# Two-part attention: the first part's products of values by probabilities between the limits' products and the fourth score

## The chip, the cores and the metric

The kernel runs on one core of one Trainium2 chip. The metric is the device time of one execution in microseconds. A core has a matrix engine (TensorE, PE in the rows; its weight loads are listed apart as PEld), a vector engine (VectorE, DVE), a scalar engine (ScalarE, ACT), a general engine (GpSimd, POOL) and a queue for transfers (SyncE, SP). Each engine works through its own instructions in order, and the engines wait for one another through semaphores.

## The reference

A decoder of four layers, each with three sublayers (attention or scan, cross-attention, feed-forward), on `x` of 8 batch rows by 128 tokens by 256 features. After each sublayer the input is added and the sum is normalised. The change concerns one sublayer, the cross-attention of layer 1:

```python
def _L1_xattn_ref(x, y, Wq, bq, ...):
    y_dca, y_main = y[:, -DCA:, :], y[:, :-DCA, :]          # 16 and 112 context tokens
    ...
    q = _ln((x @ Wq + bq).reshape(b, s1, H, HD), qn_w, qn_b)  # 16 heads of 16 features
    ...
    ctx     = _attn(qT, k, v)          # softmax over the 112 tokens
    ctx_dca = _attn(qT, k_dca, v_dca)  # a softmax of its own over the 16
    ctx = ctx + DCA_WEIGHT * ctx_dca
    return ctx @ Wo + bo
```

So each head has two softmaxes over two parts of the same 128 context tokens, and their results are added.

## The kernel before

The program is one long sequence of blocks, one or more for each sublayer. `attend` is the inner part of all five attentions that are built with it. It is written by hand: each engine has its own function in a block, and the order of its instructions is the order of the code. Four of its five uses have one part (`np_ == 1`); the use in `two_part_attention` has two (`np_ == 2`), and there one unit is one batch row with all its 16 heads, so that there are 8 units, 0 to 7.

What happens to one unit `u`:

- *scores* (`score`, line 770): four groups `r` of products of queries by masked keys, each into one of two PSUM banks in turn (groups 0 and 2 share one bank, 1 and 3 the other). VectorE takes the maximum of each head and part from the bank (`row_maximum`, line 915), and only then may the bank be written again. So score 3 waits for the maximum of group 1.
- *limits*: after the fourth maximum VectorE splits the maxima into two bfloat16 pieces (lines 932 and 933). TensorE turns them (`turn_limits`, line 779), ScalarE copies them out (line 874).
- *exponents*: TensorE makes the scores again, transposed (`exponent`, line 789), into four banks, and adds the turned limits to them by products with a matrix of zeros and ones (`limit`, line 801). ScalarE takes the exponential of the four banks (line 883), which gives `PT`.
- *reads* (`read`, line 817): products of values by probabilities, 16 for each part, part `k` into bank `6 + k`. The values have a column of ones, which gives the softmax's sum. ScalarE copies each part out (`copy_read`, line 869).
- *turned reads* (`turn_read`, line 827): TensorE transposes the two copies back into banks 6 and 7. VectorE divides by the sums and adds the parts (`out`, lines 898, 904, 909). Its last instruction signals `out_ready`, and only then may the banks 6 and 7 be written by the reads of the next unit.

TensorE's loop runs over trips `u`. In trip `u` it turns the limits of unit `u`, makes the four scores of unit `u + 1`, the turned reads of `u - 2`, the exponents and limits' products of unit `u`, and the reads of unit `u - 1`. VectorE in its trip `u` takes the maximum of group 0, then does `out(u - 3)`, then the other three maxima and the pieces, and then a share of work for a later sublayer, the rounding of ternary weights (`beside`, lines 1497 to 1500): one instruction in trips 0, 2 and 4, two in trips 1, 3 and 5, none in 6 and 7. The reads wait like this:

```python
pe.wait_ge(s.probs_ready.sem, s.probs_ready.at(2 * u + 1))
if u: ...  pe.wait_ge(s.out_ready.sem, s.out_ready.at(u - 1))
```

After the last trip come a barrier and the block that multiplies by `Wo` and normalises.

Of the kernel before, what the change touches and what calls it, by code (L numbers as in the profile page):

```python
# [423 lines left out]
def hold_clock(p, bank, times):  # L424

    for _ in range(times):
        p.nc.tensor.matmul(bank[:, :], p.c16("ident"), p.c16("after_row"), start=True, stop=True)  # L427
# [255 lines left out]
def attend(p, QT, KT, V, O, heads, causal=False, parts=((0, P),), beside=None):  # L683
# [9 lines left out]
    U = B * per_b  # L693
    np_ = len(parts)
# [4 lines left out]
    with ExitStack() as ctx, nc.Block(no_gpsimd_drain=True) as block:  # L699
# [20 lines left out]
        @block.sync  # L720
        def _(sync):
            sync.dma_start(pick_bits[:, :], p.dram["pick"][:, (np_ - 1) * 4 * P:np_ * 4 * P]).then_inc(s.loaded.up(16), 16)
# [31 lines left out]
        @block.tensor  # L754
        def _(pe):
            def score(u, r):
                b, c0 = u // per_b, (u % per_b) * span

                if r == 0:
                    pe.wait_ge(s.operands_ready.sem, s.operands_ready.at(b * DC + c0 + span - 1))  # L760
                    if u:
                        pe.wait_ge(s.negmax_ready.sem, s.negmax_ready.at(4 * (u - 1) + 2))
                elif r == 1:
                    if u:
                        pe.wait_ge(s.limitsT_ready.sem, s.limitsT_ready.at(u - 1))
                else:
                    pe.wait_ge(s.negmax_ready.sem, s.negmax_ready.at(4 * u + r - 2))
                n = per_row * P
                for k in range(span):
                    ins = nc.tensor.matmul(score_bank(r)[:, k * n:(k + 1) * n], QR[group(r), b % 2, c0 + k, :],  # L770
                                           K1[group(r), b % 2, c0 + k, :, :].rearrange("p h k -> p (h k)"), start=(k == 0),
                                           stop=(k == span - 1 and not causal))
                if causal:
                    ins = nc.tensor.matmul(score_bank(r)[:, :], p.c16("ident"), p.c16("after_row"), start=False, stop=True)
                ins.then_inc(s.scores_ready.up(), 1)

            def turn_limits(u):
                pe.wait_ge(s.limits_ready.sem, s.limits_ready.at(u))
                nc.tensor.transpose(turned, pieces[:, u % 2, :], p.c16("ident")).then_inc(s.limitsT_psum.up(), 1)

            def exponent(u):
                b, c0 = u // per_b, (u % per_b) * span
                pe.wait_ge(s.masked_ready.sem, s.masked_ready.at(b * DC + c0 + span - 1))
                if u:
                    pe.wait_ge(s.probs_ready.sem, s.probs_ready.at(2 * (u - 1) + 1))
                n = per_row * P
                for k in range(span):
                    for r in range(4):
                        nc.tensor.matmul(exponents[r][:, k * n:(k + 1) * n], KT[group(r), c0 + k, b * P:(b + 1) * P],  # L789
                                         Q1[group(r), b % 2, c0 + k, :, :].rearrange("p h q -> p (h q)"), start=(k == 0), stop=False)  # L790
                if causal:
                    for r in range(4):
                        nc.tensor.matmul(exponents[r][:, :], p.c16("ident"), p.c16("before_row"), start=False, stop=False)

            def limit(u):

                pe.wait_ge(s.limitsT_ready.sem, s.limitsT_ready.at(u))
                for slot in range(4):
                    cols = slice(slot * P, (slot + 1) * P)
                    for r in range(4):  # L800
                        ins = nc.tensor.matmul(exponents[r][:, cols], pick_rows[group(r), cols], piecesT[group(r), u % 2, :],  # L801
                                               start=False, stop=(slot == 3))
                ins.then_inc(s.exponents_ready.up(), 1)

            def read(u):
                b = u // per_b
                pe.wait_ge(s.probs_ready.sem, s.probs_ready.at(2 * u + 1))
                if u:
                    if np_ == 1:
                        pe.wait_ge(s.read_copied.sem, s.read_copied.at(u - 1))  # L810
                    else:
                        pe.wait_ge(s.out_ready.sem, s.out_ready.at(u - 1))
                for k in range(np_):
                    for slot in range(4):
                        for r in range(4):
                            at = (head_of(u, r, slot) * np_ + k) * (hd + 1)
                            ins = nc.tensor.matmul(raw_bank(k)[group(r), slot * P:(slot + 1) * P], V[:, b, at:at + 32], PT[:, u % 2, r, slot, :],  # L817
                                                   start=True, stop=True)
                    ins.then_inc(s.read_psum.up(), 1)

            def turn_read(u):
                pe.wait_ge(s.read_copied.sem, s.read_copied.at(np_ * u + np_ - 1))
                if np_ == 1 and u:
                    pe.wait_ge(s.out_ready.sem, s.out_ready.at(u - 1))
                for k in range(np_):
                    for slot in range(4):
                        ins = nc.tensor.transpose(turned_bank(k)[:, slot * P:(slot + 1) * P], heads_read[:, u % 2, k, slot, :], p.c("ident"))
                ins.then_inc(s.read_turned.up(), 1)

            for r in range(4):  # L830
                if r % 2 == 0:
                    hold_clock(p, bank[7], (6, 0, 4)[r])
                score(0, r)
            hold_clock(p, bank[7], 5)
            pe.wait_ge(s.loaded.sem, s.loaded.at(15))
            for u in range(U + 2):
                more, here = u + 1 < U, u < U
                if here:
                    turn_limits(u)
                if more:  # L840
                    score(u + 1, 0)
                if u >= 2 and np_ == 2:
                    turn_read(u - 2)
                if more:
                    score(u + 1, 1)
                if here:
                    exponent(u)
                if more:
                    score(u + 1, 2)
                if here:  # L850
                    limit(u)
                if more:
                    score(u + 1, 3)
                if u >= 2 and np_ == 1:
                    turn_read(u - 2)
                if 1 <= u <= U:
                    read(u - 1)
                if u == U:
                    hold_clock(p, bank[2], 4)

# [2268 lines left out]
```

## Time and profile before

| | |
|---|---|
| median of 3 runs | 1826.9 us (1826.01 to 1831.19) |
| the profiled execution | 1825.41 us, span of the profile 1823.5 us |
| busy in the span | PE 1544.6 us (85%), PEld 1117.9 (61%), DVE 1315.6 (72%), ACT 826.5 (45%), POOL 461.4 (25%) |
| two-part `attend` | from 953.5 us (first product) to 1019.9 us (last addition of `out`), one trip about 6.7 us |

Times in the rows are microseconds from the start of the span. A row of the timeline gives start, duration, engine, line, operation, output and inputs, the count of instructions merged, and in brackets the idle time of the engine just before it with what ended it. A product in 32-bit floats is recorded as two matrix instructions, so the 32 products of a unit's reads stand as 64.

### The profile page before, as it was taken

The numbers are of one execution on the slowest core, as the hardware profiler recorded it, in microseconds if no ns is written. First come the engines' busy times: TensorE is split into PE (matmuls) and PEld (weight loads), VectorE is DVE, ScalarE is ACT, GpSimd is POOL, SyncE is SP. The second block draws the span as 40 slices with busy tenths as digits, with TensorE's granted clock in tenths as the row PEclk, the third lists the DMA queues.
The fourth block names the chain that finished last, engine by engine and source line by source line (L and its number), as shares of the span: only waits on it lengthen the run. The fifth ranks groups of instructions, "written<-read, shape, count | busy, mean of one in ns | idle before, by whom it ended". The sixth has DMA issues, their size and how long they took to land. (4 is left out here: it accounts for less than half of the span.)

```text
span 1823.5 us, 30128 instructions
## 1 busy us (share of the span) xinstructions
PE 1544.6 (85%) x11018; PEld 1117.9 (61%) x11070; DVE 1315.6 (72%) x2274; ACT 826.5 (45%) x1288; POOL 461.4 (25%) x531
## 2 busy tenths in 40 slices
PE   6899999999899998467788769989998759889863
PEld 5678888888796566122366535678775426646631
DVE  3199999999774765699788584457676853657697
ACT  3366677666523463444344321433334232526544
POOL 2233344433242440255215102310000000405200
PEclk9999999999899998678889989999999899999975
DMA  4000000000000000100010002010000330010000
GB/s 157 24 22 29 29 29 29 26 23 23 13 1 11 4 3 7 38 0 0 0 53 2 30 14 105 2 39 10 12 18 9 110 99 29 5 62 2 2 1 24
DMA packets 18150, 49.83 MB, mean 27 GB/s; under 512 B 2035, under 2 KB 8436, under 8 KB 16886
## 3 DMA queue, kind: packets, MB, share of 16 engines
q1 hardware_dynamic: 18038, 48.31, 7.7%
q8 instruction: 74, 1.21, 0.3%
q14 instruction: 38, 0.31, 0.1%
HBM read 47.26 MB, written 1.05 MB: 26 GB/s over the span
## 5 line engine op out<-in xcount | busy, mean ns | idle before, releaser
L2248 DVE SCALAR_TENSOR_TENSOR arena<-psum,arena 128x1016 f32<-128x1016 f32 (+2 forms) x240 | 303.3, 1264 | 34.6 <-ACT arena L2185 28.9
L915 DVE TENSOR_REDUCE limits<-psum 128x4 f32<-128x512 f32 (+2 forms) x256 | 147.9, 619 | 79.0 <-PE psum L770 48.7
L2094 PE MATMUL psum<-ssm_XT_hi,ssm_split 128*128 128x512 f32 x640 | 194.2, 405 | 11.3 <-POOL ssm_split L2053 5.7
L883 ACT ACTIVATE PT<-psum 128x1024 f32<-128x1024 f32 x112 | 108.6, 1021 | 106.4 <-PE psum L801 106.4
L2094 PEld LDWEIGHTS psum<-ssm_XT_hi,ssm_split 128*128 128x128 f32 x640 | 115.6, 191 | 36.7 <-POOL ssm_split L2053 8.9
L2185 ACT ACTIVATE arena<-psum,arena 128x1024 f32<-128x1024 f32 x80 | 89.1, 1114 | 106.0 <-PE psum L2094 104.6
L770 PE MATMUL psum<-K,QR 32*128 32x256 f32 (+1 forms) x320 | 113.0, 422 | 7.4 <-DVE limits L915 5.0
L2052 POOL TENSOR_TENSOR ssm_split<-arena,const 128x256 fp32r<-128x256 f32 x80 | 58.4, 730 | 197.9 <-PE psum L2094 195.1
L2094 PE MATMUL psum<-ssm_XT_lo,ssm_split 128*128 128x512 f32 x320 | 100.5, 395 | 0.0
L427 PE MATMUL psum<-const 128*128 128x512 bf16 x240 | 74.1, 420 | 19.0 <-PEq L610 5.0
L2939 POOL TENSOR_TENSOR fed<-dtx,b_all 128x1024 f32<-128x1024 f32 x16 | 67.3, 4207 | 83.6 <-DVE state L3016 51.6
L1341 ACT ACTIVATE probs_g<-psum,negmax_g 128x128 f32<-128x128 f32 x128 | 45.2, 365 | 86.1 <-PE psum L1298 58.7
L770 PEld LDWEIGHTS psum<-K,QR 32*128 32x128 f32 x320 | 53.1, 190 | 40.6 <-DVE limits L915 18.9
L3016 DVE TENSOR_TENSOR_SCAN state<-decay,fed 128x1024 f32<-128x1024 f32 x32 | 71.4, 2271 | 2.4 <-POOL fed L2939 2.4
L789 PE MATMUL psum<-Q,KT 32*128 32x256 f32 (+1 forms) x640 | 72.8, 504 | 0.4
L817 PE MATMUL psum<-PT,V 128*32 128x128 f32 x2048 | 70.7, 284 | 2.6 <-DVE O L909 2.6
L2952 PE MATMUL psum<-bc_parts,selector 96*128 96x512 bf16 x64 | 21.6, 468 | 60.2 <-DVE read L3024 40.0
L2960 PE MATMUL psum<-read,const 128*128 128x512 f32 x128 | 71.6, 712 | 0.9 <-DVE read L3024 0.9
L2194 ACT ACTIVATE ssm_bc<-arena 128x1024 f32<-128x1024 f32 x56 | 59.4, 1061 | 24.6 <-DVE arena L2248 24.0
L2094 PEld LDWEIGHTS psum<-ssm_XT_lo,ssm_split 128*128 128x128 f32 x320 | 60.6, 189 | 13.8
L741 POOL TENSOR_TENSOR Q<-QT,const 128x256 f32<-128x256 f32 (+1 forms) x80 | 61.6, 782 | 12.0 <-DVE pieces L933 12.0
L734 POOL TENSOR_TENSOR K<-KT,const 128x256 fp32r<-128x256 f32 (+1 forms) x80 | 63.6, 806 | 0.0
(484 smaller groups left out, 3700.0 us busy)
## 6 DMA issues: line engine op xcount, KB each, us to landing
expert_mask<-in_expert_masks SPq DMA_DIRECT2D x32, 256.0 KB, 2.8
arena<-in_ssm_in SPq DMA_DIRECT2D x16, 384.0 KB, 3.0
arena<-in_L_xattn SPq DMA_DIRECT2D x1, 5120.0 KB, 15.9
arena<-in_ssm_in SPq DMA_DIRECT2D x16, 256.0 KB, 3.0
arena<-in_L_ffn SPq DMA_DIRECT2D x1, 2592.0 KB, 9.1
arena<-in_L_xattn SPq DMA_DIRECT2D x2, 1280.0 KB, 9.2
arena<-in_L_ffn SPq DMA_DIRECT2D x1, 2176.0 KB, 9.0
ssm_gated<-in_ssm_z SPq DMA_DIRECT2D x4, 512.0 KB, 5.4
```

What stands on the lines that cost most here:

```text
L427: p.nc.tensor.matmul(bank[:, :], p.c16("ident"), p.c16("after_row"), start=True, stop=True)
L770: ins = nc.tensor.matmul(score_bank(r)[:, k * n:(k + 1) * n], QR[group(r), b % 2, c0 + k, :], K1[group(r), b % 2, c0 + k, :, :].rearrange( ...
L789: nc.tensor.matmul(exponents[r][:, k * n:(k + 1) * n], KT[group(r), c0 + k, b * P:(b + 1) * P], Q1[group(r), b % 2, c0 + k, :, :].rearrang ...
L817: ins = nc.tensor.matmul(raw_bank(k)[group(r), slot * P:(slot + 1) * P], V[:, b, at:at + 32], PT[:, u % 2, r, slot, :], start=True, stop=True)
L883: nc.scalar.activation(PT[:, u % 2, 2 * k:2 * k + 2, :, :].rearrange("p r h q -> p (r h q)"), p.psum[:, (2 + 2 * k) * 512:(4 + 2 * k) * 51 ...
L915: ins = nc.vector.tensor_reduce(limits[:, u % 2, r, :, k], score_bank(r)[:, :].rearrange("p (h k) -> p h k", h=4)[:, :, lo:hi], AX.X, ALU. ...
L2094: ins = nc.tensor.matmul(bank[tile_bank(r, tile) + half][:, :], w_part(tile, kw, c), x_part(kx, c, slice(half * 512, (half + 1) * 512)), s ...
L2185: nc.scalar.activation(conv[:, (r + tile) % 2, :], tile_psum(r, tile), ACT.Copy, scale=tap_now[:, r, tile, TAPS - 1:TAPS]).then_inc(s.tap_ ...
L2248: ins = nc.vector.scalar_tensor_tensor(out[:, :, ago:], product[:, :, :P - ago], tap, out[:, :, ago:], ALU.mult, ALU.add)
L2939: nc.gpsimd.tensor_tensor(fed[:, 0, :], dtx[:, 0, :], b_all[:, r, :], ALU.mult).then_inc(s.input_ready.up(trips), 1)
L2960: ins = nc.tensor.matmul(bank[2 * c + half][:, :], p.c("ident"), read[:, r, c, cols(half)], start=False, stop=False)
L3016: nc.vector.tensor_tensor_scan(state[:, c, :], decay[:, c, :], fed[:, c, :], 0.0, ALU.mult, ALU.add).then_inc(s.state_ready.up(trips), 1)
```

## The change

Where there are two parts, TensorE does the reads of the first part (`k = 0`) right after the limits' products, ahead of the fourth score; the reads of the second part stay behind it. Both calls carry the same two waits. With one part nothing is moved.

```diff
-            def read(u):
+            def read(u, which):
                 b = u // per_b
                 pe.wait_ge(s.probs_ready.sem, s.probs_ready.at(2 * u + 1))
...
-                for k in range(np_):
+                for k in which:
                     for slot in range(4):
...
                 if here:
                     limit(u)
+                if 1 <= u <= U and np_ == 2:
+                    read(u - 1, (0,))
                 if more:
                     score(u + 1, 3)
                 if u >= 2 and np_ == 1:
                     turn_read(u - 2)
                 if 1 <= u <= U:
-                    read(u - 1)
+                    read(u - 1, (0,) if np_ == 1 else (1,))
```

TensorE's order in the middle of the stage, before: limits' products (L801), the fourth score (L770), the reads (L817), and the next trip's turned limits (L779), the first score (L770) and the turned reads (L827).

```order
L801 MATMUL psum<-piecesT,pick 128x128 [waits limitsT_ready]
L801 MATMUL psum<-piecesT,pick 128x128 x15
L770 MATMUL psum<-K_4,QR 128x256 [waits negmax_ready]
L770 MATMUL psum<-K_4,QR 128x256
L817 MATMUL psum<-PT,V 32x128 [waits out_ready,probs_ready]
L817 MATMUL psum<-PT,V 32x128 x31
L779 MATMUL psum<-const,pieces 128x128 [waits limits_ready]
L770 MATMUL psum<-K_4,QR 128x256 [waits negmax_ready,operands_ready]
```

The same place in the changed kernel:

```order
L801 MATMUL psum<-piecesT,pick 128x128 [waits limitsT_ready]
L801 MATMUL psum<-piecesT,pick 128x128 x15
L817 MATMUL psum<-PT,V 32x128 [waits out_ready,probs_ready]
L817 MATMUL psum<-PT,V 32x128 x15
L770 MATMUL psum<-K_4,QR 128x256 [waits negmax_ready]
L770 MATMUL psum<-K_4,QR 128x256
L817 MATMUL psum<-PT,V 32x128 [waits out_ready,probs_ready]
L817 MATMUL psum<-PT,V 32x128 x15
L779 MATMUL psum<-const,pieces 128x128 [waits limits_ready]
L770 MATMUL psum<-K_4,QR 128x256 [waits negmax_ready,operands_ready]
```

Sixteen products and a wait for `out_ready` have moved ahead of the fourth score; this is so in the six trips 1 to 6. At the end of the stage there is no next score, and the order of the products stays as it was, except that the waits stand twice. Changed kernel, TensorE, trip 7 and the reads that follow:

```order
L801 MATMUL psum<-piecesT,pick 128x128 x15
L817 MATMUL psum<-PT,V 32x128 [waits out_ready,probs_ready]
L817 MATMUL psum<-PT,V 32x128 x15
L817 MATMUL psum<-PT,V 32x128 [waits out_ready,probs_ready]
L817 MATMUL psum<-PT,V 32x128 x15
L827 MATMUL psum<-const,heads_read 128x128 [waits read_copied]
```

On that engine nothing else moves, and the other engines keep their order.

## Rows read from the trace of the kernel before

**Rows 1.** Windows, three trips: length, busy time of each engine, granted clock.
```profile
964.52:971.61 7.09, 7.09 (x105) 6.30 (x106) 5.70 (x13) 3.05 (x5) 5.78 (x8) 0.53 0.01 2
978.31:985.03 6.72, 5.61 (x117) 4.62 (x113) 6.54 (x20) 3.28 (x5) 3.91 (x6) 1.00 0.01 2
985.03:991.72 6.69, 5.62 (x117) 4.63 (x114) 5.75 (x19) 3.29 (x5) 3.40 (x6) 1.00 0.00 0
```
**Rows 2.** Timeline of TensorE, trip 4, to the start of trip 5.
```profile
985.03 0.23 PE L779 MATMUL psum<-const,pieces 128*128 128x128 bf16 x1
985.19 0.50 PE L770 MATMUL psum<-K,QR 32*128 32x256 f32 x2
985.81 1.09 PE L827 MATMUL psum<-const,heads_read 128*128 128x128 f32 x8
...
987.95 0.50 PE L801 MATMUL psum<-piecesT,pick 32*128 32x128 bf16 x11
989.41 0.50 PE L770 MATMUL psum<-K,QR 32*128 32x256 f32 x2 [0.96 <-DVE limits L915]
989.83 1.96 PE L817 MATMUL psum<-PT,V 128*32 128x128 f32 x64
991.72 0.23 PE L779 MATMUL psum<-const,pieces 128*128 128x128 bf16 x1
```
**Rows 3.** Timeline of VectorE, trips 3 and 4.
```profile
977.32 0.19 DVE L932 CAST pieces<-limits 128x32 bf16<-128x32 f32 x1
...
984.04 0.19 DVE L932 CAST pieces<-limits 128x32 bf16<-128x32 f32 x1
...
985.80 0.75 DVE L915 TENSOR_REDUCE limits<-psum 128x4 f32<-128x448 f32 x2 [0.41 <-PE psum L770]
986.94 0.37 DVE L898 RECIPROCAL rsum<-psum 128x16 f32<-128x16 f32 x2 [0.39 <-PE psum L827]
...
988.26 0.42 DVE L909 TENSOR_TENSOR O<-half 128x256 f32<-128x256 f32 x1
988.60 2.09 DVE L915 TENSOR_REDUCE limits<-psum 128x4 f32<-128x448 f32 x6
990.73 0.19 DVE L932 CAST pieces<-limits 128x32 bf16<-128x32 f32 x1
990.95 0.20 DVE L933 TENSOR_TENSOR pieces<-limits,pieces 128x32 bf16<-128x32 f32 x1
```
**Rows 4.** Timeline of ScalarE, trip 4: exponentials, and the second part's copy.
```profile
988.50 1.94 ACT L883 ACTIVATE PT<-psum 128x1024 f32<-128x1024 f32 x2 [2.57 <-PE psum L801]
...
991.86 0.58 ACT L869 COPY heads_read<-psum 128x512 f32<-128x512 f32 x1 [0.28 <-PE psum L817]
```
**Rows 5.** Waits from 975 to 1005 us: sum, times, longest.
```profile
PE psum L770 <- DVE limits L915: 5.0, 5, 1.1
```
**Rows 6.** Timeline at the stage's end, trips 6 and 7, both engines.
```profile
1002.96 0.50 PE L770 MATMUL psum<-K,QR 32*128 32x256 f32 x2 [0.95 <-DVE limits L915]
...
1006.04 1.09 PE L827 MATMUL psum<-const,heads_read 128*128 128x128 f32 x8 [0.55 <-ACT heads_read L869]
...
1009.07 1.95 PE L817 MATMUL psum<-PT,V 128*32 128x128 f32 x64 [0.63 <-DVE O L909]
...
1008.50 0.42 DVE L909 TENSOR_TENSOR O<-half 128x256 f32<-128x256 f32 x1
```
**Rows 7.** Timeline of TensorE's weight loads, trips 4 and 5.
```profile
986.83 0.18 PEld L770 LDWEIGHTS psum<-K,QR 32*128 32x128 f32 x1 [0.17 <-issue]
...
991.72 0.10 PEld L779 LDWEIGHTS psum<-const,pieces 128*128 128x128 bf16 x1 [0.20 <-issue]
```
**Rows 8.** The stage's first trips: timeline of both engines, and a window.
```profile
964.27 0.20 DVE L933 TENSOR_TENSOR pieces<-limits,pieces 128x32 bf16<-128x32 f32 x1
...
964.52 0.29 PE L779 MATMUL psum<-const,pieces 128*128 128x128 bf16 x1 [1.30 <-DVE pieces L933]
...
966.00:968.00 2.00, 2.00 (x35) 1.96 (x29) 1.77 (x6) 0.00 (x0) 2.00 (x4) 0.50 0.00 0
```

## The prediction

> **What bounds the kernel now.** I read the page's list of costly groups first, to see where the moved products stand: the reads (L817) run in five stages, and only the one of the two-part attention, 66 us of a span of 1823.5, is touched. Then windows of that stage trip by trip, then the timelines of TensorE, VectorE and ScalarE in one trip side by side, and at last the list of waits.
>
> The windows show trips of equal length, 6.7 us, at a granted clock of 1.00, in which TensorE is busy for only 5.6 us [rows 1]. The list of waits says where the missing microsecond is: score 3 waits for VectorE's maxima five times, 5.0 us in all [rows 5]. VectorE is busy for 6.54 of 6.72 us in trip 3 and for 5.75 of 6.69 in trip 4 [rows 1]. So the trips are of two kinds. In trip 3 (and 5), where VectorE rounds with two instructions, it is the bound: from one cast to the next (977.32 to 984.04, 6.72 us) it hardly stops [rows 3]. In trips 2, 4 and 6 it has gaps of some 0.4 us twice, ended by TensorE [rows 3], and the bound is a ring through three engines. I follow it in trip 4 [rows 2, 3, 4]:
>
> - turned limits to turned reads, 985.03 to 985.81: 0.78. The copy of the second part holds it; the like copy one trip on ends at 991.86 + 0.58 = 992.44.
> - turned reads to VectorE's reciprocal, 986.94: 1.13.
> - reciprocal to the maximum of group 1, 988.60: 1.66.
> - that to score 3, 989.41: 0.81, which is the 0.96 us wait of TensorE.
> - score 3 to the reads, 0.42; the reads to the next turned limits, 991.72: 1.89.
>
> The sum is 6.69 us, the trip's whole length. The reader is to see that the reads stand on this ring with their full 1.89 us while TensorE stands idle just ahead of them.
>
> **The change part by part.** No product is added or removed. Sixteen products of each of six units (trips 1 to 6) go ahead of score 3, with the wait for `out_ready`; a second pair of waits behind it is already met. It takes one half of the reads off the way from score 3 to the next turned limits, and puts it on the way from `out` to score 3.
>
> *Start of the first half.* The limits' products end at 987.95 + 0.50 = 988.45 [rows 2]; `out` ends at 988.26 + 0.42 = 988.68 [rows 3]. So the moved wait is really waited for. Where reads wait for `out` in the rows, at the end of the stage, they start 1009.07 - 1008.92 = 0.15 behind it [rows 6]: start at 988.83.
>
> *Length.* 1.89 us includes the pause of 0.20 in the weight loads, behind the reads and before a product of another shape [rows 7], so one half is (1.89 - 0.20) / 2 = 0.85, and 1.05 with such a pause. Before, reads were never followed by a score, so this pause is not shown for that pair; it lies between 0 (loads run ahead) and 0.20, and the neighbour, a score behind transposes, has 0.17 [rows 7]. I take 0.20. Score 3 then starts at 989.88 instead of 989.41: **0.47 later**, and queued behind it are the second half, the turned limits and the rest of TensorE's trip. Who waits is VectorE: a maximum starts 0.61 after its score starts (985.19 to 985.80) [rows 2, 3], and score 3 at 989.41 was in time for a maximum at 990.00. It has no slack, so the maximum, the cast and the pieces come 0.48 later too.
>
> *The way on.* From score 3 to the next turned limits: 0.61 to the maximum, 0.73 to the cast (990.00 to 990.73), 0.42 to the end of the pieces (990.73 to 991.15) [rows 3], 0.05 to TensorE (964.47 to 964.52) [rows 8]. That is 1.81, against 0.42 + 1.89 = 2.31 before: the second half of the reads now ends ahead of the pieces. Turned limits to turned reads become 0.16 + 0.42 = 0.58, not 0.78: the second copy now ends some 2.03 us behind score 3 (0.42, 0.97 for half of the 1.96, 0.06, 0.58), before the 2.39 at which it is asked for. ScalarE is no hindrance: the exponentials end at 990.44 and the first copy can follow at once [rows 4].
>
> *A trip of the first kind* becomes 1.28 + 1.81 + 0.58 + 1.13 + 1.66 = 6.46: **0.23 shorter**. *A trip in which VectorE is the bound* gets its 0.48 as idle time of VectorE: **0.48 longer**. Trip 1 runs at half clock with TensorE busy all through (7.09 of 7.09) [rows 1], so there the order of the same products costs nothing and gains nothing: score 3 moves within what is filled.
>
> *The sum*, as delay of score 3 against before: trip 2 +0.48; trip 3 +0.48 = 0.96; trip 4 -0.23 = 0.73; trip 5 +0.48 = 1.21; trip 6 -0.23 = 0.98. Then the stage runs out: before, the turned reads of trip 7 came 1006.04 - 1002.96 = 3.08 behind score 3 [rows 6], held by the copy; now the copy ends 2.03 behind it and they start at 2.09, 0.99 sooner. All that follows hangs on them. Total 0.98 - 0.99 = **-0.01 us: no change**.
>
> *Bounds.* With no pause and the wait answered in 0.05, score 3 is 0.17 later per trip: delays +0.17, +0.34, -0.19, 0, -0.53, and with the exit -1.5 us. With a pause of 0.50 instead of 0.20 (over twice the widest row), the same recursion ends at +1.5 us. The profiled execution took 1825.41 us, 1.91 more than its span and 1.5 under the median, so the forecast counts from the median: 1826.9 + 0 = 1826.9 us, by mechanism 1825.4 to 1828.4.
>
> A rule is weighed here. The rows show a load of another shape pausing 0.17 to 0.20 behind full-height products [rows 7]. The Trainium skill ("TensorE: Matmul & The Clock Gate", Part 2, on loading the stationary operand) says that the queue pulls weight loads ahead of products in flight when the row groups don't conflict or when the load goes to the background buffer. By that rule score 3's loads would hide behind the first half of the reads, 0.28 later instead of 0.48, and the same recursion would end near -1.0 us; by the rows it ends at 0. I keep to the rows.
>
> **The rivals.**
>
> *Faster: the wait simply goes.* If the first half fills TensorE's idle time and VectorE is not held, at most all 5.0 us of rows 5 are won: 1821.9. For it: the idle time is there in every trip. Against: `out` ends 0.23 behind the limits' products, so the hole is half gone before the moved reads may start, and VectorE is full in trips 3 and 5.
>
> *Slower: VectorE is held and nothing comes back.* If the copies or the turned reads wait for something else at the exit and in trips 4 and 6, the five delays of 0.48 add up: +2.4, 1829.3. For it: score 3 has no slack. Against: the copies' times in rows 4.
>
> *Slower by more: the clock falls.* In this stage the clock went to 0.50 at 966, the lower of its two levels, after TensorE had stood for 1.30 us [rows 8]. If the new order lets it fall once and it stays down for the five trips, a trip costs at least the 7.09 of trip 1, which had no turned reads, plus 1.02 for these: 8.1 against 6.7, +7 us, 1834. It decides from four such trips on (5.6 us). Against: the gap ahead of the moved reads is 0.38 (988.45 to 988.83), shorter than the 0.96 at which the clock held. The Trainium skill (the same page, Part 1, "The two states you'll see") has the clock set by how busy the engine has lately been; by that rule the new order holds the upper level as well, and the granted 1.00 of trips 3 and 4 agrees.
>
> *The change does nothing at all*: the two waits are met in another order and each trip keeps its length; its time is the forecast's too.
>
> **How the numbers follow.** What a measurement of this kernel can tell is about 0.3%, 5.5 us. The forecast (with the idle rival) has 0.80, the faster one 0.08, VectorE held 0.08, the clock 0.04. Of the faster case 5.0 us are still inside the 0.3%, so I give 0.03 for more; of the slower ones the clock's 0.04. So 0.03 faster, 0.93 within, 0.04 slower. The range takes the mechanism's own, 1825.4 to 1828.4, the spread of the runs shown (0.9 below the median, 4.3 above) and most of the two middle rivals: 1823 to 1831.
>
> **What would show it.** In the changed profile, in trips 2 to 6: reads of 32 records behind the limits' products, ended by DVE `O`; score 3 waiting for nothing of its own and some 1.3 us behind the maximum of group 1; an idle of VectorE of some 0.5 us ahead of its last maximum; trips of about 6.5 and 7.2 us in turn; no wait for the copies in trips 4 and 6. Wrong it is if the trips are all shorter than 6.6, if VectorE's maxima follow one another as now, if the clock is under 1.00 between 972 and 1017 us, or if the stage's length from 971.6 to the last `out` changes by over 1.5 us either way.

## The result, and the profile after

The changed kernel takes 1831.16 us (median of 20 runs), the kernel before 1827.72 us in 20 runs of the same session. One of the 20 was disturbed (2767.81 us) and is left out of the ratio; the other 19 lie between 1828.88 and 1836.03, with a median of 1831.13. The ratio is 1.002, 95% interval 1.0011 to 1.0029: slower by 0.2%, some 3.4 us. That is less than the 0.3% I had named as the bound of what can be told, but 20 runs of each tell it, and it lies just above the top of my range.

The profiled execution took 1831.18 us, span 1829.3, which is 5.8 more than the span before. The stage's first score starts 1.5 us later than before, in code that is the same; the stage itself is 3.0 us longer (from its first score to the end of the last turned reads, 65.8 for 62.8 us), and 1.3 us are added behind it. The windows of trips 1 to 6 (length, busy PE, PEld, DVE, ACT and POOL, then the granted clock) answer to [rows 1]:

```profile
966.08:974.17 8.09, 8.09 (x105) 6.54 (x105) 5.48 (x13) 2.99 (x5) 4.40 (x6) 0.50 0.01 2
974.17:982.60 8.43, 8.14 (x118) 6.49 (x114) 5.37 (x19) 3.40 (x6) 2.85 (x5) 0.68 0.01 3
982.60:989.76 7.16, 5.75 (x113) 4.60 (x114) 6.62 (x20) 3.27 (x6) 3.92 (x5) 1.00 0.01 2
989.76:996.41 6.65, 5.75 (x114) 4.61 (x114) 6.06 (x19) 3.18 (x6) 3.40 (x5) 1.00 0.00 0
996.41:1003.72 7.31, 5.86 (x114) 4.69 (x114) 6.71 (x19) 3.29 (x6) 4.05 (x5) 1.00 0.01 2
1003.72:1010.14 6.42, 5.75 (x113) 4.59 (x114) 4.91 (x17) 3.16 (x6) 1.18 (x2) 1.00 0.01 3
```

The trips 2, 5 and 6 of before, not shown so far:

```profile
971.61:978.31 6.70, 5.62 (x118) 4.63 (x114) 5.40 (x18) 3.28 (x5) 1.98 (x4) 1.00 0.01 4
991.72:998.59 6.87, 5.62 (x118) 4.63 (x114) 6.12 (x19) 3.28 (x5) 4.04 (x6) 1.00 0.01 2
998.59:1005.27 6.68, 5.61 (x117) 4.62 (x114) 4.83 (x17) 3.28 (x5) 0.69 (x2) 1.00 0.01 2
```

The reader is to see that the loss stands at the top. Trip 1 took 8.09 us for 7.09 and trip 2 8.43 for 6.70, together 2.73 more, and the clock goes with most of it: before it was at 1.00 from trip 2 on, now it is at its lower level (0.50) until about 979.6, 5.4 us into trip 2. It stays there for 13.7 us, where before it stayed for 6.8. Windows of that stretch after:

```profile
972.00:976.00 4.00, 4.00 (x41) 2.96 (x41) 2.71 (x7) 1.06 (x3) 2.31 (x4) 0.50 0.00 0
976.00:980.00 4.00, 4.00 (x50) 3.29 (x52) 2.79 (x11) 0.10 (x1) 1.02 (x2) 0.55 0.01 2
980.00:982.00 2.00, 2.00 (x62) 1.67 (x58) 1.02 (x4) 2.00 (x3) 0.00 (x0) 1.00 0.03 8
```

TensorE is recorded as busy all the time there, and yet the clock stays down. Trips 3 to 6 are the ones that the prediction worked out: 7.16, 6.65, 7.31 and 6.42 against 6.72, 6.69, 6.87 and 6.68, 0.58 more in sum. Trip 4 of TensorE answers to [rows 2], and VectorE's rows beside it to [rows 3]:

```profile
993.60 1.08 PE L817 MATMUL psum<-PT,V 128*32 128x128 f32 x32 [0.61 <-DVE O L911]
994.61 0.49 PE L770 MATMUL psum<-K,QR 32*128 32x256 f32 x2
995.04 1.08 PE L817 MATMUL psum<-PT,V 128*32 128x128 f32 x32
996.41 0.23 PE L779 MATMUL psum<-const,pieces 128*128 128x128 bf16 x1 [0.29 <-DVE pieces L935]
```
```profile
992.80 0.65 DVE L911 TENSOR_TENSOR O<-half 128x256 f32<-128x256 f32 x1
993.38 1.40 DVE L917 TENSOR_REDUCE limits<-psum 128x4 f32<-128x448 f32 x4
995.15 0.76 DVE L917 TENSOR_REDUCE limits<-psum 128x4 f32<-128x448 f32 x2 [0.36 <-PE psum L770]
```

The moved reads start 0.15 behind the end of `O` (992.80 + 0.65), the score follows 1.01 later and waits for nothing of its own, VectorE stands idle ahead of its last maximum, and the turned limits now wait for the pieces.

Behind the stage one place stands out, the causal attention of layer 2, some 110 us on. Its turned limits in two trips that follow one another, after:

```profile
1132.94 0.23 PE L779 MATMUL psum<-const,pieces 128*128 128x128 bf16 x1 [1.21 <-DVE pieces L935]
1142.65 0.23 PE L779 MATMUL psum<-const,pieces 128*128 128x128 bf16 x1 [0.20 <-DVE pieces L935]
```

and the same two before:

```profile
1128.40 0.23 PE L779 MATMUL psum<-const,pieces 128*128 128x128 bf16 x1 [1.21 <-DVE pieces L933]
1135.08 0.23 PE L779 MATMUL psum<-const,pieces 128*128 128x128 bf16 x1 [0.20 <-DVE pieces L933]
```

The trip between them takes 9.71 us instead of 6.68, 3.03 more, in code that the change doesn't touch; from 1133 to 1139 the granted clock is 0.52 there, before it was 1.00 from 1130 to 1138. Further on some 1.8 us come back.

### The profile page after: what moved, and what is told of

Its sections match the earlier page's. It is cut to its first block and busy times, and to the rows that moved or that the text cites. A ratio compares the mean times of both kernels' runs of the same rounds, so it can differ in the third digit from the quotient of the medians.

```text
span 1829.3 us, 30135 instructions
## 1 busy us (share of the span) xinstructions
PE 1545.0 (84%) x11018; PEld 1117.7 (61%) x11070; DVE 1318.4 (72%) x2274; ACT 826.0 (45%) x1288; POOL 461.3 (25%) x531
## 3 DMA queue, kind: packets, MB, share of 16 engines
q8 instruction: 74, 1.21, 0.3%
HBM read 47.26 MB, written 1.05 MB: 26 GB/s over the span
## 5 line engine op out<-in xcount | busy, mean ns | idle before, releaser
L770 PE MATMUL psum<-K,QR 32*128 32x256 f32 (+1 forms) x320 | 114.1, 426 | 2.3 <-issue 1.3
L817 PE MATMUL psum<-PT,V 128*32 128x128 f32 x2048 | 71.8, 284 | 5.8 <-DVE O L911 3.6
L770 PEld LDWEIGHTS psum<-K,QR 32*128 32x128 f32 x320 | 53.7, 193 | 37.0 <-DVE limits L917 13.1
L817 PEld LDWEIGHTS psum<-PT,V 128*32 128x32 f32 x2048 | 54.6, 113 | 16.9 <-issue 13.0
```

## The experiments

Three questions: is the later clock in trips 1 and 2 due to the change, does the new order cost anything by itself, and is the loss in the causal attention chance? The edits are shown against the changed kernel.

### The change in trip 1 alone

```diff
-                if 1 <= u <= U and np_ == 2:
+                early = np_ == 2 and u == 1
+                if early:
                     read(u - 1, (0,))
...
-                    read(u - 1, (0,) if np_ == 1 else (1,))
+                    read(u - 1, (1,) if early else tuple(range(np_)))
```

> The first part's reads go ahead of the fourth score in trip 1 alone; all other trips are as before. Theory (clock): the loss comes from trip 1, where score 3 now cuts the unit's reads in two while TensorE is at the lower clock level, and the clock rises 6.8 us later: trips 1 and 2 together take about 16.5 us as in the changed kernel (13.8 before), and the whole is about 2.7 us slower than before. Rival (steady order): the loss comes from the trips in which VectorE is held, and the later clock was chance: trips 1 and 2 take about 13.8 us, and the time is that of before within 0.5 us.

Measured: 1833.43 us (12 runs) beside 1827.73 (32 runs of the kernel before, which serve for the next three too), ratio 1.0027 (1.0017 to 1.0036). That is 4.9 us by the ratio and 5.7 by the medians, more than the 2.7 expected: trip 1's order alone costs no less than the whole change. The profile, though, was of a run of 1828.63, one of two below 1832; trips 1 and 2 took 14.35 us in it, and the clock was back at 973.2, 6.8 us after its fall, as before. So the same kernel was run once more.

> The kernel with the change in trip 1 alone once more, to see a profile of another run: its first profile was of one of its fastest runs (1828.6, where the median is 1833.4), had its clock change at other places from the stage's beginning on, and showed 14.35 us for trips 1 and 2. Theory (clock): a profile of a run near 1833 shows trips 1 and 2 with 16 us or more and the clock rising some 7 us later than before. Rival: trips 1 and 2 take 14.3 us in such a run too, and its extra time lies elsewhere.

Measured: 1833.41 us (4 runs) beside 1827.43 (23 runs), ratio 1.0033 (1.0018 to 1.0047), and now a profile of a run of 1833.13, windows of trips 1 and 2:

```profile
965.01:973.10 8.09, 8.09 (x105) 6.55 (x106) 5.48 (x13) 3.00 (x5) 4.40 (x6) 0.50 0.01 2
973.10:980.83 7.73, 7.73 (x117) 6.45 (x114) 5.65 (x19) 2.76 (x5) 3.22 (x6) 0.65 0.01 3
```

15.82 us for 13.79, just under the 16 expected, with the late clock: 13.7 us at the lower level. It is 2.0 more, not the 2.7 of the whole change, since trip 2 has the old order. Its causal attention lost time as well: 10.82 us between the two turned limits in place of 6.68 (1131.33 to 1142.15).

### The change from trip 2 on

```diff
-                if 1 <= u <= U and np_ == 2:
+                early = np_ == 2 and 2 <= u <= U
+                if early:
                     read(u - 1, (0,))
...
-                    read(u - 1, (0,) if np_ == 1 else (1,))
+                    read(u - 1, (1,) if early else tuple(range(np_)))
```

> The reads of the first part go ahead of the fourth score in trips 2 to 6, while trip 1 keeps the order of before. Theory (clock): the clock rises as before, trips 1 and 2 take about 13.8 us (less 0.0 to 0.2), the stage is 0.0 to 0.3 us longer than before, as the recursion of the prediction says, and the time is that of before. Rival (steady order): the whole loss stays, about 3 us.

Measured: 1828.32 us (11 runs), ratio 1.0004 (0.9993 to 1.0015): no change.

```profile
965.67:972.77 7.10, 7.10 (x106) 6.30 (x106) 5.70 (x13) 3.04 (x5) 5.79 (x8) 0.53 0.01 2
972.77:979.38 6.61, 5.82 (x117) 4.58 (x113) 4.95 (x18) 3.39 (x6) 1.47 (x3) 1.00 0.01 4
```

With the old order in trip 1 the clock is back at 1.00 in trip 2, and the stage is 0.2 us longer than before. The interval alone reaches up to 2.7 us, so it is the stage's length that makes the rival fall, by which the order costs some 3 us in the steady trips.

### Both parts' reads ahead of the score, trip 1 alone

```diff
-                if 1 <= u <= U and np_ == 2:
-                    read(u - 1, (0,))
+                early = np_ == 2 and u == 1
+                if early:
+                    read(u - 1, (0, 1))
                 if more:
                     score(u + 1, 3)
...
-                if 1 <= u <= U:
-                    read(u - 1, (0,) if np_ == 1 else (1,))
+                if 1 <= u <= U and not early:
+                    read(u - 1, tuple(range(np_)))
```

> In trip 1 alone both parts' reads go ahead of the fourth score, in one piece; all other trips are as before. If it matters that the reads are cut in two, the clock rises as before, trips 1 and 2 take about 14 us and the time is that of before within 0.5 us. If it matters that reads stand ahead of the score at all, the clock rises later as in the changed kernel and the loss is about 3 us. If it is chance, either.

Measured: 1836.8 us (9 runs), ratio 1.0032 (1.0018 to 1.0046; it is not the quotient of the medians, which lie 9.1 us apart), so not the time of before; but the profile shows another way to it:

```profile
970.66 3.42 PE L817 MATMUL psum<-PT,V 128*32 128x128 f32 x64
974.00 0.50 PE L770 MATMUL psum<-K,QR 32*128 32x256 f32 x2
975.81 0.23 PE L779 MATMUL psum<-const,pieces 128*128 128x128 bf16 x1 [1.30 <-DVE pieces L936]
```

With the reads in one piece the clock did rise in time: the lower level lasted 6.8 us, as before, and the score takes 0.50, its full-clock duration. But the limits now come late, TensorE stands for 1.30 us, and the clock falls again: the window from 978 to 980 has 0.50. This run, of 1839.1 us, also lost 4.1 and 3.2 us in two trips of the causal attention. Half of each expectation held. In this one profile reads ahead of the score don't delay the rise unless they are cut; what exactly keeps the clock down behind the cut reads stays open.

### Products in the gap ahead of trip 1

```diff
                     score(u + 1, 3)
+                if u == 0 and np_ == 2:
+                    hold_clock(p, bank[7], 5)
```

on the order of before.

> The order of before, with five products of 512 columns more at the end of trip 0, into a bank that is not yet in use, where TensorE stands idle for 1.30 us before trip 1. Theory (clock): the clock doesn't fall there, trip 1 takes some 5.5 to 6.7 us in place of 7.09 and trip 2 the same 6.7, so 0.5 to 1.5 us faster than before. Rival: the fall has another cause (the scores and exponents of trip 0), the clock falls all the same and the time is that of before, or up to 0.5 us longer where the added products delay trip 1.

Measured: 1827.66 us (11 runs), ratio 0.9995 (0.9986 to 1.0003).

```profile
965.53:970.97 5.44, 4.92 (x105) 3.88 (x106) 5.34 (x13) 2.72 (x5) 4.42 (x6) 1.00 0.02 3
```

The clock held and trip 1 was 1.65 us shorter than its 7.09, as expected. The whole gained nothing of the 0.5 to 1.5 us expected, since the clock now fell at the end of the stage (0.50 from 1020 to 1022, behind 2.18 us without products), where it had stayed up, and the 1.65 went there.

### The whole change, and the gap filled

The change, with the two lines above.

> The whole change, and the five products that fill TensorE's 1.30 us ahead of trip 1. Theory (the clock in trips 1 and 2 is what the change costs): with the clock up through trips 1 and 2 the cost is gone; the stage is as long as with the filled gap alone, +0.2 us for trips 3 to 7, and the time is that of the kernel with the filled gap alone within 0.5 us (about 1828). Rival (the new order itself costs): the stage stays some 3 us longer, about 1830.6.

Measured: 1827.8 us (11 runs) beside 1827.43, ratio 1.0005 (0.9996 to 1.0014): with the clock held in trips 1 and 2 the loss is gone.

```profile
965.66:971.60 5.94, 5.14 (x106) 3.82 (x106) 4.92 (x13) 3.17 (x6) 3.92 (x5) 1.00 0.01 3
971.60:978.18 6.58, 5.75 (x114) 4.60 (x114) 5.92 (x19) 3.17 (x6) 3.34 (x5) 1.00 0.01 4
```

At full clock the new order costs 0.50 in trip 1, by the score that waits behind the reads. The stage is 0.57 longer than with the gap filled alone, 0.4 over what I expected. The clock held at the stage's end too, but the profiled run, of 1830.09 us, lost 4.1 us in the causal attention:

```profile
1128.51 0.23 PE L779 MATMUL psum<-const,pieces 128*128 128x128 bf16 x1 [1.21 <-DVE pieces L938]
1139.31 0.29 PE L779 MATMUL psum<-const,pieces 128*128 128x128 bf16 x1
```

10.80 us where 6.68 stood, and the first of the two came only 0.11 us later than before (1128.40).

### The order of before, 3 us later

```diff
                 if u == U:
-                    hold_clock(p, bank[2], 4)
+                    hold_clock(p, bank[2], 4 if np_ == 1 else 18)
```

> The order of before, with 14 more of the products that stand ahead of the last turned reads, about 3.0 us, in which TensorE is busy: the stage itself is as before up to there, and all that follows comes 3.0 us later, as in the changed kernel. Theory (knock-on): the stages behind it are hit by the clock in other places when they come later; in the causal attention 110 us on, the clock falls for some us and 3 us more are lost, so most runs come out near 1833, as most of those with the change in trip 1 alone. Rival: what follows is only later: 1830.7, and the runs of 5 us more are no oftener than before (one in five).

Measured: 1834.16 us (5 runs) beside 1827.43, ratio 1.0035 (1.0022 to 1.0049): 6.7 us by the medians for a push of 3.1. In the causal attention:

```profile
1131.52 0.23 PE L779 MATMUL psum<-const,pieces 128*128 128x128 bf16 x1 [1.22 <-DVE pieces L936]
1141.22 0.23 PE L779 MATMUL psum<-const,pieces 128*128 128x128 bf16 x1 [0.20 <-DVE pieces L936]
```

9.70 us where 6.68 stood. All five runs took 1831.91 us or more: coming later by this much is enough, the reads' order isn't needed for it. How late decides only in part. In the ten profiles with this gap unfilled the clock held where the turned limits came at 1128.40 (before), 1129.40, 1129.71, 1130.34 and 1130.55 (one gap filled, the change from trip 2 on, both gaps filled, the first run of trip 1 alone), and fell where they came at 1131.33, 1131.52, 1132.94 and 1133.19 (trip 1 alone again, this kernel, the whole change, the reads in one piece), but also at 1128.51, in the change with the gap filled.

### Also the gap ahead of the last reads

The order of before, the gap ahead of trip 1 filled, and six products into bank 1 ahead of the last reads.

> The order of before, the five products ahead of trip 1, and six more of the same kind in TensorE's 1.93 us ahead of the last reads. With the first gap filled alone the stage was 1.65 us shorter, but all of it was lost between the last reads and the next block, where the clock fell, which it does not do before. If that gap is why it fell, the clock stays up and about 1.6 us are kept: some 1826. If it falls for another cause, the time is 1827.7 as with one gap filled, or up to 0.3 us more for the added products.

Measured: 1827.42 us (11 runs), ratio 1.0002 (0.9993 to 1.0011). The clock fell at the stage's end all the same, and nothing was kept: that gap is not the cause, or not the only one.

### The same gap filled in all five attentions

```diff
                     score(u + 1, 3)
+                if u == 0:
+                    hold_clock(p, bank[7], 5)
```

once on the order of before, once with the whole change, and once on the order of before with products at the end of the two-part stage too (six ahead of the last reads, seven behind the last turned reads).

> The order of before, and five products of 512 columns at the end of trip 0 in all five attentions, where TensorE stands idle for 1.2 to 1.3 us before trip 1 (1.21 us in the causal one). Theory: the knock-on in the causal attention is the same fall of the clock behind the same gap, so with the gaps filled no run is 5 us longer than the rest; the median is 1827.4 or up to 2 us less, as the gain of 1.65 us in the two-part attention has been lost at its end so far. Rival: the clock in the causal attention falls for another cause; runs near 1832 stay, and the five groups of products cost up to 1 us.

> The whole change with the same five gaps filled. Theory: stage by stage its profile differs from that of before with all gaps filled by the stage's own 0.6 us at most; the causal attention shows no half clock, and the time is within 0.7 us of the kernel with all gaps filled (in the kernel with the change and one gap filled, the profiled run lost 4.2 us in the causal attention). Rival: the order itself costs 3 us: 1830.5.

> The order of before, all five gaps filled, and at the end of the two-part attention six products ahead of the last reads and seven behind the last turned reads, so that TensorE has no idle time over 1 us there. If the fall of the clock at the stage's end comes of that idle time (2.2 us before the next block), the clock stays up and 1.6 us are kept: some 1825.5. If not, the time is that of all gaps filled.

Measured, beside 1827.5 us (25 runs): the order of before 1825.86 us (12 runs), ratio 0.9982 (0.9972 to 0.9992); with the change 1822.72 us (7 runs), ratio 0.9974 (0.9963 to 0.9984); with the end filled 1826.15 us (11 runs), ratio 0.9995 (0.9986 to 1.0003). The causal attention of the second, whole:

```profile
1124.00:1142.00 18.00, 17.66 (x204) 9.88 (x200) 8.64 (x19) 7.08 (x11) 6.03 (x12) 1.00 0.01 2
```

No half clock there, and in none of the 30 runs of these three a time of 1829 us or more, which 2 of the 25 of before have and 4 of the 11 with the change and one gap filled. So the knock-on agrees with a fall behind the same kind of gap, but it isn't shown to be one: 2 of 25 is too few to tell from none, the three profiles come to that place at 1126.91 to 1130.27, where the unfilled gap mostly kept the clock too, and no kernel with the gaps filled was pushed.

The first two beat the kernel before. Which of them is better isn't shown, since their intervals overlap; I had expected them within 0.7 us, and the medians lie 3.1 apart, the one with the change ahead. Its rival, 1830.5, falls. With the end filled the stage kept the time (1.24 us shorter than before, the clock at 1.00 to its end), but its profile lost 1.8 us by 1210 us of the span, where the clock stood at 0.83 from 1200 on; before, it stood at 0.66 from 1190 to 1200. That the gain went there is argued from one profile.

## Why the prediction was wrong, point by point

- *Trip 1 "costs nothing and gains nothing".* This is the step that failed. I argued from TensorE being busy all through [rows 1]: the same products in another order would take the same time. But the clock's return was part of that trip, I had taken it as given, and it came 6.8 us later. Nor is the order free at a fixed clock: at 1.00 it costs 0.50 us in trip 1, and at the lower level some 0.6 by an estimate, since the old trip ran its last 0.4 us at full clock and would else have taken some 7.5, not 8.09. Measured: 2.7 us in trips 1 and 2, 2.0 of them also with the old order in trip 2; with trip 1 left alone the loss is gone, with trip 1 changed alone it is there, and with the clock held it is gone again. I had the clock as a rival, and looked for a *fall* in the steady trips only, at idle time of 0.38 us, giving it 0.04. Its place was the *rise* ahead of them. Two of my signs of being wrong came: the clock is under 1.00 between 972 and 979.6, and from the end of trip 1 to the last `out` the stage takes 50.68 us for 48.71.
- *"All that follows hangs on them".* I moved everything behind the stage by the same amount. A push of 3.1 us cost 6.7. So a delay in this program has a price of its own, and so has a gain: filling one gap won 1.65 us in trip 1 and lost it at the stage's end.
- *The delays of trips 2 to 6.* Right in mechanism and nearly in size. In the kernel changed from trip 2 on the five trips took 34.16 us for 33.66, +0.50 where the recursion has 0.48; the exit gave back 0.36 instead of 0.49, as half of the reads took 1.08 us and not the 0.97 I had put. In the changed kernel trips 3 and 5 were 0.44 longer (expected 0.48), trip 6 0.26 shorter (0.23) and trip 4 only 0.04. In trip 4 one term was mis-sized, the 1.66 from the reciprocal to the maximum of group 1: it took 1.90 (991.48 to 993.38), because `O` took 0.65 us for 0.42. GpSimd's products for `Q` ran beside it, after and before:

```profile
991.99 1.18 POOL L741 TENSOR_TENSOR Q<-QT,const 128x256 f32<-128x256 f32 x2
986.75 1.18 POOL L741 TENSOR_TENSOR Q<-QT,const 128x256 f32<-128x256 f32 x2
```

  After, they end 0.37 behind the start of `O` (992.80); before, they had ended 0.33 ahead of it (988.26). In this stage, in every profile, `O` takes 0.42 or 0.43 us with at most 0.14 us of GpSimd's work beside it, 0.46 or 0.47 with 0.18 or 0.19, 0.57 or 0.58 with 0.28 to 0.30, and 0.65 with 0.37 or more. That the one slows the other is argued from this; no run moved GpSimd's work.
- *The pause between reads and score.* The score came 1.01 us behind the reads, I had taken 1.05, and a sum without the pause would have had 0.85. The Trainium skill ("TensorE: Matmul & The Clock Gate", Part 2) has loads pulled ahead of products in flight when the row groups don't conflict or the load goes to the background buffer; by it I had, in a second sum, let the score's loads hide behind the reads. This trace does not show them hidden: from 979 to 1010 us nine pauses stand ahead of the score's loads, five of 0.20 behind the moved reads and four of 0.17 behind the turned reads. I had not asked whether the row groups conflict, and the rows have the reads on 128 rows and the score on 32.

```profile
PEld psum L770 <- issue: 1.7, 9, 0.2
```

- *The bound of 0.3%.* With 20 runs of each the interval is 0.18% wide, so 0.2% could be told; 0.93 on "within" said little about the sign.

## What to carry to other kernels

Where a stage's first trips run at the lower clock, don't count a reordering there as free because the matrix engine is busy in the rows: look where the clock rises, and what stands ahead of that, and ask whether the order costs time at the full clock too. Price a small delay or gain by what the stages behind do with it, and test that by pushing the old kernel by the same amount. Idle time of about 1.2 us at the start of a pipelined stage was worth filling here, in every stage at once (0.18% faster, 0.08 to 0.28) and not in one (0.05%, which the runs can't tell from nothing).

## What the runs showed of the hardware

In the changed kernel TensorE's granted clock stayed at 0.50 from 966.1 to 979.6 us while its rows show it busy without a gap. Behind the unfilled gap ahead of trip 1 the lower level lasted 13.7 us in 2 of the 3 profiles with the reads cut in trip 1, and 6.8 us in the third (trip 1 alone, the run of 1828.63) and in the four with the reads uncut. In that third one the clock fell 0.3 us after trip 1 began, in the other six 0.1 to 0.2 us ahead of it; whether that matters stays open. Busy time as the profile counts it is thus not by itself what brings the clock back.

The clock fell at an idle time of 1.30 us in the two-part attention, in all seven profiles that have it unfilled, and at one of 1.21 us in the causal attention in five of ten. There the same gap behind the same products kept 1.00 in one run and not in another, and neither the order of the reads nor how late the stage came says which in every case.
